# First pairs of scores ahead of the transposes in four slots, with K evacuated by ScalarE and the split of q and k last on VectorE

**Profile.** How to read it: one execution, slowest core, us unless ns; L and a number is a source line. 1 busy time by engine, 2 the same in 40 slices (tenths; PEclk the granted TensorE clock), 3 DMA queues, 4 the chain that set the end, 5 groups by cost and what they waited for, 6 DMA issues and landing times.

```text
span 167.8 us, 5019 instructions
## 1 busy us (share of the span) xinstructions
PE 155.1 (92%) x1815; PEld 127.7 (76%) x1815; DVE 116.0 (69%) x309; ACT 118.3 (71%) x236; POOL 93.4 (56%) x258
## 2 busy tenths in 40 slices
PE   7998989999999899999899889999999899999993
PEld 5476767877877678799668778778777677799893
DVE  6668878897898765459238977887988776335122
ACT  4358788899988687973768466989997676962420
POOL 8665459878718577777777345466544055560000
PEclk9999999999999999999999999999999999999999
DMA  5955843034230640043000003441330000001101
GB/s 132 296 168 151 297 105 91 22 109 110 73 105 4 156 156 2 0 133 104 0 0 2 4 0 83 106 111 13 97 107 4 0 4 0 4 0 37 35 20 54
DMA packets 10134, 12.15 MB, mean 72 GB/s; under 512 B 878, under 2 KB 9718, under 8 KB 10110
## 3 DMA queue, kind: packets, MB, share of 16 engines
q1 hardware_dynamic: 9790, 11.76, 23.9%
q10 hardware_dynamic: 320, 0.07, 0.2%
HBM read 11.01 MB, written 0.81 MB: 70 GB/s over the span
## 4 chain that ended last, share of the span: by engine, by line
PE 65%; DVE 12%; POOL 8%; ACT 6%; issue 5%; DMA 2%; POOLq 0%; DVEq 0%; ACTq 0%
PE S L1013 10%; PE bank L1145 9%; DVE nm L785 8%; PE bank L1081 8%; PE S L1127 7%; PE bank L1110 4%; PE bank L977 4%; PE bank L1065 3%; PE bank L956 3%; PE bank L967 3%; PE bank L993 3%; PE bank L1096 2%; PE bank L1155 2%; PE S L1004 2%; DMA cT<-in_cond_t 2%
## 5 line engine op out<-in xcount | busy, mean ns | idle before, releaser
L785 DVE TENSOR_REDUCE nm<-S 128x8 f32<-128x1024 f32 x32 | 39.0, 1220 | 1.5 <-PE S L1004 0.9
L529 ACT ACTIVATE Pr<-S 128x1024 f32<-128x1024 f32 x32 | 32.8, 1026 | 6.3 <-PE S L1013 5.8
L405 POOL TENSOR_TENSOR HS<-hf,HS 128x128 fp32r<-128x128 f32 x28 | 13.0, 463 | 37.8 <-ACT HS L481 37.7
L1013 PE MATMUL S<-Q2T,KT 32*128 32x128 f32 x256 | 21.1, 281 | 3.2 <-DVE nm L785 3.1
L1013 PEld LDWEIGHTS S<-Q2T,KT 32*128 32x128 f32 x256 | 17.0, 185 | 9.3 <-ACT Pr L529 5.9
L1145 PE MATMUL bank<-w,GE 128*128 128x144 f32 (+1 forms) x160 | 22.3, 290 | 0.2 <-DVE tmp L818 0.2
L1127 PE MATMUL S<-HTM,w 128*128 128x512 f32 x80 | 22.2, 410 | 0.0
L1145 PEld LDWEIGHTS bank<-w,GE 128*128 128x128 f32 (+1 forms) x160 | 20.5, 190 | 0.8 <-DVE tmp L818 0.4
L1004 PE MATMUL S<-KT,Q1T 27*128 27x128 f32 x256 | 19.8, 283 | 0.0
L389 POOL TENSOR_TENSOR rstd<-veps,mhalf 128x1 f32<-128x1 f32 x32 | 17.6, 551 | 2.7
L1081 PE MATMUL bank<-Pr,V 128*32 128x128 f32 x512 | 17.5, 276 | 0.2 <-ACT Pr L529 0.2
(11 more groups left out here) (108 smaller groups left out, 326.3 us busy)
## 6 DMA issues: line engine op xcount, KB each, us to landing
MOD<-ada_scratch SPq DMA_DIRECT2D x12, 432.0 KB, 3.7
MOD<-ada_scratch SPq DMA_DIRECT2D x2, 864.0 KB, 6.5
wada<-in_w_ada SPq DMA_DIRECT2D x4, 216.0 KB, 4.6
raw<-in_w_fc SPq DMA_DIRECT2D x2, 288.0 KB
w<-in_w_fc SPq DMA_DIRECT2D x2, 288.0 KB
out_x<-X SPq DMA_DIRECT2D x8, 72.0 KB, 1.6
raw_q<-in_w_qkv SPq DMA_DIRECT2D x2, 216.0 KB
X<-in_x SPq DMA_DIRECT2D x1, 360.0 KB, 5.5
```

Source lines behind the costliest of these rows:

```text
L405: nc.gpsimd.tensor_tensor(hs[:, LO_A:LO_A + P], h[:, 0:P], hs[:, 0:P].bitcast(F32), ALU.subtract)
L529: nc.scalar.activation(Pr[:, half * HALF:(half + 1) * HALF], S2[:], ACT.Exp, scale=SCALE).then_inc(exp_done[half], 1)
L785: nc.vector.tensor_reduce(nm[:, n % 2, half * H // 2:(half + 1) * H // 2], s1_bank(b, half)[:].rearrange("p (h t) -> p h t", t=T), AX.X, A ...
L1013: last = nc.tensor.matmul(S2[:, k * BANK + g * T:k * BANK + (g + 1) * T], KT[r, n % 3, c], Q2T[r, c], start=True, stop=True)
```

**Starting point.**

- time, median of 3 runs: 170.4 us (169.87 to 171.77)
- profiled execution: 169.58 us, its span 167.8 us
- TensorE matmuls busy: 155.1 us, 92%
- weight loads busy: 127.7 us, 76%
- ScalarE busy: 118.3 us, 71%
- VectorE busy: 116.0 us, 69%
- GpSimd busy: 93.4 us, 56%
- row maxima, line 785, VectorE: 32 of 1220 ns
- exponentials, line 529, ScalarE: 32 of 1026 ns
- evacuation of KT, VectorE line 779 / ScalarE line 511: 0.69 / 0.59 us
- evacuation of Q1T, ScalarE line 517: 0.59 us

**Computes.**

```python
ada = silu(c) @ W_ada + b_ada               # shift, scale, gate for both halves
h = layernorm(x) * (1 + scale_msa) + shift_msa
q, k, v = heads(h @ W_qkv + b_qkv)
attn = softmax((q * D**-0.5) @ k.T, axis=-1)
x = x + gate_msa * ((attn @ v) @ W_proj + b_proj)
h = layernorm(x) * (1 + scale_mlp) + shift_mlp
x = x + gate_mlp * (gelu(h @ W_fc1 + b_fc1) @ W_fc2 + b_fc2)
```

**Modification.** It acts on slots 2 to 5 of each layer (`pair_first`). TensorE computes the first pairs of scores (`pair_x`) first of all, then transposes OT, h, q, k and o, and goes on with the qkv product. ScalarE starts the slot with the exponential of the first half, evacuates K of these slots' batches (3 to 6; before, 5 and 6 only) right after Q1, takes the copy of o before the cast of q and k, and moves the high part of h and the copy of V behind the evacuation of Q2. VectorE does `low_qk` behind `gate` instead of ahead of the maxima of the second pairs.

```diff
--- before.py
+++ after.py
@@ -230,7 +230,11 @@
         FIRST_NORMS = 3
 
         def k_on_scalar(b):
-            return GB < b < B - 1
+            return 2 < b < B - 1
+
+        def pair_first(i):
+
+            return 2 <= i < B - 2
 
         def transposes(i):
 
@@ -567,8 +571,8 @@
                 q0, n0 = 2 * B * l, B * l
                 if l == 0 and i == 1:
                     exp_half(n0, 0)
-                if 0 <= i + 1 < B and k_on_scalar(i + 1):
-                    evac_kt(n0 + i + 1)
+                if pair_first(i):
+                    exp_half(n0 + i - 1, 0)
                 for q in transposes(i)[0:1] if not late_transposes(i) else []:
                     if q < B:
                         evac_ht(q0 + q, n0 + q)
@@ -579,17 +583,22 @@
                     gelu(NG * l, 0, 1)
                 if 0 <= i + 1 < B:
                     evac_q1(n0 + i + 1)
+                if pair_first(i):
+                    evac_kt(n0 + i + 1)
+                    evac_o(n0 + i - 2)
+                    act.wait_ge(qkv_done, n0 + i + 3)
+                    cast_qk(n0 + i + 2)
                 if i in (6, 7) and l + 1 < L:
                     if i == 6:
                         act.wait_ge(qkv_done, n0 + B)
                     high_weights(i - 6, l + 1, raw_q, wq, 3 * C, raw_q_in, wq_hi)
-                if 0 <= i - 1 < B and (l > 0 or i > 1):
+                if 0 <= i - 1 < B and (l > 0 or i > 1) and not pair_first(i):
                     exp_half(n0 + i - 1, 0)
                 for q in late_transposes(i):
                     evac_htm(q0 + q, n0 + q - B)
-                if 0 <= i + 2 < B:
+                if 0 <= i + 2 < B and not pair_first(i):
                     split_qkv(n0 + i + 2)
-                if 0 <= i - 2 < B:
+                if 0 <= i - 2 < B and not pair_first(i):
                     evac_o(n0 + i - 2)
                 if i < 1:
                     for q in norms(i):
@@ -601,11 +610,15 @@
                 if i == B:
                     high_part(q0 + norms(i)[0])
                     nc.scalar.activation(table[:], mhalf[:], ACT.Gelu_apprx_tanh)
-                elif 1 <= i <= B - 4 or i >= B - 1:
+                elif (1 <= i <= B - 4 or i >= B - 1) and not pair_first(i):
                     for q in split_norms(i)[0]:
                         high_part(q0 + q)
                 if 0 <= i < B:
                     evac_q2(n0 + i)
+                if pair_first(i):
+                    for q in split_norms(i)[0] if i <= B - 4 else []:
+                        high_part(q0 + q)
+                    copy_v(n0 + i + 2)
                 for q in transposes(i)[1:]:
                     evac_htm(q0 + q, n0 + q - B)
                 if 0 <= i - 1 < B:
@@ -862,6 +875,8 @@
                     shift_mlp(q0 + q, l, q - B)
                 if 0 <= i - 2 < B:
                     gate(n - 2, i - 2)
+                if pair_first(i):
+                    low_qk(n + 2)
                 for q in norms(i + 1) if i < LAST else [2 * B - 1]:
                     stats(l, q)
 
@@ -1178,7 +1193,10 @@
                     pe.wait_ge(split_done, n + 2)
                     pe.wait_ge(lo_done, n + 2)
                     transpose_h(q0 + 2)
-                if 0 <= i + 1 < B:
+                if pair_first(i):
+                    pair_x(i, n)
+                    transpose_ot(l, i - 2, n - 2)
+                elif 0 <= i + 1 < B:
                     transpose_k(l, i + 1, n + 1)
                 if l > 0 and i == 0:
                     transpose_q(1, n + 1)
@@ -1192,17 +1210,20 @@
                     transpose_h(q0 + q)
                 if 0 <= i + 1 < B and (l == 0 or i > 0):
                     transpose_q(i + 1, n + 1)
+                if pair_first(i):
+                    transpose_k(l, i + 1, n + 1)
+                    transpose_o(n - 2)
                 if l > 0 and i == 1:
                     fc2(l - 1, GB + 2, n - 1 - B + GB + 2)
                 if l > 0 and i == 0:
                     qkv(l, i + 2, q0 + i + 2, n + 2)
                 if i == B:
                     pair_x(i, n)
-                if 0 <= i - 2 < B:
+                if 0 <= i - 2 < B and not pair_first(i):
                     transpose_ot(l, i - 2, n - 2)
                 if i == LAST:
                     fc1(l, 0, 2)
-                if 0 < i < B and (l > 0 or i > 1):
+                if 0 < i < B and (l > 0 or i > 1) and not pair_first(i):
                     pair_x(i, n)
                 if i == B:
                     fc1(l, 0, 0)
```

**Forecast.** TensorE was taken to set the pace, with 0.46 us a slot waiting for the softmax maxima. Losses of 0.6 us twice, less 0.4 us gained, gave +0.8 us: 171.2 us, range 169.0 to 173.4.

**After the run.** New time over old: 1.0097, so slower.

| | before | after |
|---|---|---|
| time, median of 20 executions each | 170.36 us | 172.62 us |
| lowest to highest | 169.75 to 172.10 us | 171.15 to 175.04 us |
| profiled execution, its span | 169.58 us, 167.8 us | 171.15 us, 169.3 us |
| TensorE, ScalarE, VectorE busy | 155.1, 118.3, 116.0 us | 155.5, 119.5, 112.7 us |

The ratio of after to before is 1.0097, with a 95% interval of 1.0068 to 1.0125; it leaves out the six executions of the changed kernel that lay more than 1.5% above its fastest, which the plain medians keep. In 12 of its 20 executions TensorE's mean granted clock was 0.97 to 0.99, and six of these are still in the ratio; the eight at 1.00 have a median of 171.3 us. The profiled execution is one of the eight. The experiments come back to the clock.

The account below looks back on a forecast made before the run.

Parts of the forecast that it names:

- What bounds the kernel: In the changed slots TensorE sets the pace, but stands still 0.46 us ahead of the second pairs for the softmax maxima.
- The gain per slot: Slots with first pairs moved ahead: second pairs start at 3.3 us, slot lasts 5.95 to 6.05 us, gaining 0 to 0.1.
- the 0.4 us of the sum: Total gain forecast over 8 slots from moving the first pairs ahead of the transposes.
- the path over ScalarE: After its exponential (0.7 to 1.7), ScalarE does HT, Q1, KT, 0.4 to 0.5 us apart; KT is there at 3.2.
- The cost of the late split: Slot 6, old order, starts with K, whose split ends last on VectorE behind V: 0.4 us idle per layer.
- Work at the end of a slot on VectorE: Slots 3 and 4, with two statistics or an MLP norm at the end: normalise starts some 0.2 us late.
- The sum: Whole kernel: 0.6 us lost twice, less 0.4 us gained, gives +0.8 us.
- The strongest way to slower: ScalarE, with K in all four slots, limits every slot at 6.25 us: 172.9 us; slower by over 1% had chance 0.35.
- The rival that the hidden transposes pay 0.3 us a slot: Transposes hidden under the maxima save 0.3 us a slot: 168.3 us; faster by over 1% had chance 0.22.
- the 1.2 us that were put against it: Forecast losses over both layers, 0.6 us twice: slot 6's idle 0.4 us and the normalise's late start of some 0.2 us.

**Why the prediction's number held, though two of its terms missed.**

**The main cause.** Moving the first pairs of scores ahead of the transposes gained 0.20 to 0.25 us in five of the six slots 2 to 4 of the two layers, and one step placed last in slot 5 lost more than that. In slot 5 of each layer TensorE has to transpose h of the first MLP norm into the PSUM bank in which q, k and V of batch 7 lie until they are split. The change copies V behind Q2's evacuation and makes the low part of q and k behind the gate, and TensorE stood still for 1.47 us in layer 0 and 1.46 us in layer 1. With V and that low part put early again in slot 5 alone, and all else as changed, the kernel took 168.13 us, 0.9897 (0.9875 to 0.9918) of the kernel before, where the full change took 1.0097 (1.0068 to 1.0125) of it. The loss of that one order is thus 2% of the time, and the rest of the change is worth 1%. In spans at full clock the order costs 3.1 us (169.3 and 166.2 us).

**What bounds the kernel: held.** The prediction said that TensorE sets the pace and stands still 0.46 us a slot for the maxima. After the change the maxima are off the chain that ended last in slots 2 to 4, TensorE's waits for them fall from 11 (3.1 us) to 4 (1.3 us), and a slot of layer 1 lasts 5.82 us instead of 6.05.

**The gain per slot: mechanism right, size wrong.** The prediction took the maxima to end 3.0 us into the slot, as VectorE normalises first and that now waits for the transposes of OT, and KT from ScalarE to be there at 3.2, with the second pairs at 3.3: a gain of 0 to 0.1 us a slot. Both things happen in that order, but 0.12 to 0.2 us sooner: maxima at 2.81, KT at 3.08, second pairs at 3.15. What follows them takes 2.67 us, as the prediction had it (2.66). The slot lasts 5.82 us where it lasted 6.05, a gain of 0.23 us. Over slots 2 to 4 of both layers it is 1.17 us, and with slot 5 mended 1.6 us over all eight (the spans are 166.2 and 167.8 us), against the 0.4 us of the sum. The mis-sized term is the path over ScalarE. The prediction had HT, Q1 and KT done 1.5 us behind the exponential, 0.5 us for each, the upper end of its own 0.4 to 0.5; they were done 1.35 us behind it (105.37 to 106.72), as they start 0.35 and 0.48 us apart though each shows 0.47 to 0.62 us. The sum then took 0.05 us a slot, where its own second pairs at 3.3 and 2.66 us behind them leave 0.09.

**The cost of the late split: right cause, wrong place and size.** The prediction saw that the split of q and k ends last, behind V, and looked for the first one who needs it. It named the transposes of K at the start of slot 6 and gave 0.4 us a layer. The step that failed is that search: within slot 5 itself TensorE has another instruction on the same bank, the transpose of the MLP norm's h, and it sits ahead of the values and so 1.4 us before the transposes of K. There the wait was 1.46 us, and when the transposes of K came (128.59 in layer 1) the split had ended 1.4 us earlier (127.16), so that they had no wait for it. With that transpose moved behind the values the kernel took 170.01 us, 0.9995 of before. With only the copy of V put early the kernel still took 171.22 us and waited 1.27 and 1.11 us, as the low part stayed behind the gate; the low part alone cannot be early, since it waits for the copy of V.

**Work at the end of a slot on VectorE: small.** The prediction let VectorE start the normalisation 0.2 us late in slots where it has two statistics or an MLP norm to do at the end. One delay of 0.41 us is seen, in layer 0, at the start of slot 5: VectorE's MLP norm waited 0.50 us up to 43.42, for the norm's `rstd`, which GpSimd finished at 43.33, so the gate behind it read its bank until 44.14, and the transposes of OT into that bank started at 44.26. In layer 1 there is none.

**The sum.** Predicted: 0.4 us gained and 1.2 us lost. Measured in the slots: 1.17 us gained in slots 2 to 4 and 2.69 us lost in slot 5, which is +1.5 us where +0.8 was forecast. The medians differ by 2.3 us, as they have the falls of the clock in them, which no term held. That 172.6 us lay in the range of 169.0 to 173.4 is in part luck: both terms were too small, the gain by 0.8 us and the loss by 1.5 us, and these errors cancel in part.

**The rivals.** The strongest way to slower that was named, ScalarE overloaded by K in all four slots, is refuted: with K of batches 3 and 4 given to ScalarE in the kernel before, and nothing else changed, the time was 170.19 us, 1.0015 (0.9997 to 1.0033), and in the changed kernel slots 2 to 4 of layer 1 last 5.8 us, not the 6.25 us that this rival gave them. The rival that the hidden transposes pay 0.3 us a slot and bring 168.3 us came close once slot 5 was mended, with 0.2 us a slot and 168.13 us. Its price does not follow from the prediction's terms, though: eight times 0.3 us less the 1.2 us that were put against it give 169.2 us, and the same sum for ScalarE at 6.25 us a slot gives 173.2 us, not 172.9.

**What no term held: the clock.** The change also made TensorE's clock fall in some executions. In one series the nine executions of the kernel before all had a mean granted clock of 1.00, and the changed kernel 0.99 in four of six; in the first series it had 0.97 to 0.99 in 12 of 20. In the one that was profiled the clock went to half right behind the standstill in slot 5 of layer 1 and stayed there for 3.4 us, which cost 1.2 us. With six unread matmuls laid into that standstill and the wait kept, all six executions had 0.999 or 1.000, and the median was 171.51 us where it had been 172.54. The Trainium skill, "TensorE: Matmul & The Clock Gate", section "Part 1: The HAM clock gate", lists two states of the array's clock, half rate at 1.2 GHz and full rate at 2.4 GHz; the trace agrees, with 0.51 over those 3.4 us and 1.00 ahead of and behind them.

**What to carry to other kernels.**

When a step that frees a buffer is moved later, list every instruction that writes this buffer, in the order of the engine that issues them, also those taken only in one iteration: the one that waits may belong to another stage (here the MLP norm's h in one slot of eight). A steady-state slot tells what the change is worth (0.23 us), but the irregular slots at the edges decide the sum (1.46 us), so cost those one by one. Where TensorE is the limit and works nearly without a gap, a single long standstill on it may cost more than its length, here 1.2 us more in some executions.

**What the hardware showed that I had not expected.**

- A standstill of 1.46 us in the midst of dense work was followed, in the one execution with a lower clock that was profiled, by TensorE at half clock for 3.4 us. It did not always happen: in the same execution the same wait in the other layer left the clock at 1.00, and in the other profiled execution of the changed kernel both waits did. What decides it stays open.
- Filling a wait is free only where there is one: the same six matmuls cost nothing measurable inside the wait (171.51 us, where the changed kernel's two executions at a clock of 1.00, on another chip, took 171.47 and 171.91 us) and 1.23 us each time where TensorE had none.
